# Reordering of three engines' queues in a language-model tower: segment products first, attention's second mask and output norm earlier

## The edit

No operation is added or taken away. In `prepare`, TensorE runs the segment products of groups 0 and 1 before the first bias sums. In `attend`, GpSimd runs the output norm of tile n-3 before the residual adds of tile n-4 and both residual adds before the norm of q and k. In the diff a word such as `vaug` stands for the unchanged instruction that writes it. The vector engine runs, after the first mask: low half of `op`, first table product, sums of squares, second table product, second mask, the two rotation adds, `vaug`, `fpad`, `og`, and the state's update at the end of the step instead of the next step's start. The lists of the scalar engine and, in `attend`, of TensorE stay as they were.

```diff
@@ prepare, tensor @@
+            def segments(i):
+                pe.wait_ge(s.h_ok, prev(i, 2))
+                for k in range(2):
+                    mm = pe.matmul(bank[k][:, 0:2 * D], hotT[:, i * P:(i + 1) * P],
+                                   v.segw[:, 2 * k:2 * k + 2, :].rearrange("s b d -> s (b d)"),
+                                   start=True, stop=True)
+                mm.then_inc(s.seg_mm, 1)
             def step(tile, n):
-                if tile(0):
...
+                if n == 0:
+                    segments(0)
+                    segments(1)
+                elif n >= 2 and tile(0):
+                    segments(n)
@@ attend, gpsimd: order of one step @@
-                x1buf(4); oms, orn(3); kcol, ms, rn(0); hbuf(4)
+                oms, orn(3); x1buf(4); hbuf(4); kcol, ms, rn(0)
@@ attend, vector @@
-                if tile(3):
-                    dve.wait_ge(s.a_past, done(n))
-                    dve.tensor_tensor(kept, kept, stmp[:]...).then_inc(s.a_state, 1)
                 if tile(2):
                     n, b, i = tile(2)
                     mask(n, 0)
+                if tile(3):
+                    n, b, i = tile(3)
+                    dve.wait_ge(s.a_ohi, done(n))
+                    dve.scalar_tensor_tensor(op[:, 1, :], on[:], orn[:, 0:1], op[:, 0, :],
+                                             ALU.mult, ALU.subtract).then_inc(s.a_olo, 1)
                 if tile(1):
                     dve.wait_ge(s.a_qn, done(n))
-                    dve.tensor_tensor(t1[:], qn[:], table(0), ALU.mult).then_inc(s.a_t1, 1)
-                    dve.tensor_tensor(qn[:], qn[:], table(1), ALU.mult).then_inc(s.a_t2, 1)
+                    dve.tensor_tensor(t1[:], qn[:], table(i, 0), ALU.mult).then_inc(s.a_t1, 1)
+                if tile(0):
+                    dve.wait_ge(s.a_sq, done(n))
+                    dve.tensor_reduce(ssum[:], ...).then_inc(s.a_sum, 1)
+                if tile(1):
+                    dve.tensor_tensor(qn[:], qn[:], table(i, 1), ALU.mult).then_inc(s.a_t2, 1)
+                if tile(2):
+                    mask(tile(2)[0], 1)
+                if tile(1):
                     dve.wait_ge(s.a_t1, done(n))
                     dve.wait_ge(s.a_t2, done(n))
...
-                if tile(0): ssum
-                if tile(3): op[:, 1, :]
-                if tile(2):
-                    mask(tile(2)[0], 1)
+                if tile(0): vaug
                 if tile(1): fpad
-                if tile(0): vaug
                 if tile(0): og
+                if tile(2):
+                    dve.wait_ge(s.a_past, done(n))
+                    dve.tensor_tensor(kept, kept, stmp[:]...).then_inc(s.a_state, 1)
                 if tile(2): den, rden, on
```

More of the change, by code:

```diff
@@ L951, in step @@
             def step(tile):
[L952 to L957, removed]
                 if tile(3):
@@ L965, in step @@
                     pool.tensor_tensor(orn[:], oms[:], v.neghalf[:, 0:1], ALU.pow).then_inc(s.a_orn, 1)
+                if tile(4):
+                    n, b, i = tile(4)
+                    pool.wait_ge(s.a_upd, done(n))
+                    xr = row(v.x1buf, n)
+                    pool.tensor_tensor(xr, xr, upd[:], ALU.add).then_inc(s.a_x1, 1)
+                if tile(4):
+                    n, b, i = tile(4)
+                    wait_alone(pool, s.a_x1, done(n))
+                    hr = row(v.hbuf, n)
+                    pool.tensor_tensor(hr, hr, row(v.x1buf, n), ALU.add).then_inc(s.a_hx, 1)
                 if tile(0):
@@ L977, in step @@
                     pool.tensor_tensor(rn[:], ms[:], v.neghalf[:, 0:NQ], ALU.pow).then_inc(s.a_rn, 1)
[L978 to L983, removed]
             pipeline(pool, step)
@@ L1156, in mask, with table @@
                                       ALU.mult).then_inc(s.a_mask, 1)
+            def table(i, k):
+                return v.rope[:, k, :, bass.ds(i, 1), :].broadcast_to([P, 2, H, DH])
             def step(tile):
-                if tile(3):
-                    n, b, i = tile(3)
-                    dve.wait_ge(s.a_past, done(n))
-                    kept = state[:, b, :, 0:DV]
-                    dve.tensor_tensor(kept, kept, stmp[:].rearrange("p (h d) -> p h d", d=DV),
-                                      ALU.add).then_inc(s.a_state, 1)
                 if tile(2):
@@ L1193, in step @@
                     dve.wait_ge(s.a_qn, done(n))
-                    def table(k):
-                        return v.rope[:, k, :, bass.ds(i, 1), :].broadcast_to([P, 2, H, DH])
-                    dve.tensor_tensor(t1[:], qn[:], table(0), ALU.mult).then_inc(s.a_t1, 1)
-                    dve.tensor_tensor(qn[:], qn[:], table(1), ALU.mult).then_inc(s.a_t2, 1)
+                    dve.tensor_tensor(t1[:], qn[:], table(i, 0), ALU.mult).then_inc(s.a_t1, 1)
+                if tile(0):
+                    n, b, i = tile(0)
+                    dve.wait_ge(s.a_sq, done(n))
+                    dve.wait_ge(s.a_ms, done(n) - 1)
+                    dve.tensor_reduce(ssum[:], sq[:].rearrange("p (h d) -> p h d", d=DH),
+                                      AX.X, ALU.add).then_inc(s.a_sum, 1)
+                if tile(1):
+                    n, b, i = tile(1)
+                    dve.tensor_tensor(qn[:], qn[:], table(i, 1), ALU.mult).then_inc(s.a_t2, 1)
+                if tile(2):
+                    mask(tile(2)[0], 1)
+                if tile(1):
+                    n, b, i = tile(1)
                     dve.wait_ge(s.a_t1, done(n))
@@ L1208, in step @@
                     n, b, i = tile(0)
[L1209 to L1217, removed]
-                if tile(2):
-                    mask(tile(2)[0], 1)
+                    dve.wait_ge(s.a_vo, done(n))
+                    dve.wait_ge(s.a_o, done(n) - NB)
+                    dve.tensor_tensor(vaug[:, b, :, 0:DH], VO[:, 0:D].rearrange("p (h d) -> p h d", d=DH),
+                                      v.gates[:, bass.ds(n, 1), :].rearrange("p o (h u) -> p (o h) u", u=1)
+                                      .broadcast_to([P, H, DH]), ALU.mult).then_inc(s.a_vaug, 1)
                 if tile(1):
@@ L1228, in step @@
                     n, b, i = tile(0)
[L1229 to L1236, removed]
                     dve.wait_ge(s.a_tanh, done(n))
@@ L1239, in step @@
                                              ALU.add, ALU.mult).then_inc(s.a_og, 1)
+                if tile(2):
+                    n, b, i = tile(2)
+                    dve.wait_ge(s.a_past, done(n))
+                    kept = state[:, b, :, 0:DV]
+                    dve.tensor_tensor(kept, kept, stmp[:].rearrange("p (h d) -> p h d", d=DV),
+                                      ALU.add).then_inc(s.a_state, 1)
                 if tile(2):
```

## The computation

```python
h = segm_table[seg] + pos + token_table[ids]                 # preparation
x = layernorm(h)
latent = silu(rmsnorm(x) @ w_comp)
q, k, v = split(latent @ w_qkv)                              # 12 heads of 16
q_f, k_f = elu(rope(rmsnorm(q))) + 1, elu(rope(rmsnorm(k))) + 1
# linear attention: sums over the past, kept as a state, and a masked product inside a tile
out = (q_f . cumsum(k_f v gate dt / df) * df) / clip(q_f . cumsum(k_f dt / df) * df)
x = x + (rmsnorm(out) @ w_proj) * silu(latent @ w_outgate)
h = h + x + (silu(rmsnorm(x) @ w1) * (rmsnorm(x) @ w2)) @ w3
h = h + mixture_of_16_experts(layernorm(h))                  # top 3 and one shared
```

## Baseline

| what | value |
|---|---|
| median time | 1019.05 us |
| profiled execution, its own time | 1016.75 us |
| its span | 1014.8 us |
| TensorE busy | 820.1 us (81%) |
| vector engine busy | 741.5 us (73%) |
| GpSimd busy | 682.9 us (67%) |
| scalar engine busy | 585.6 us (58%) |
| granted clock, 250 to 340 us | 1.00 |
| start of `den` in two successive tiles | 341.29 and 350.10 us |
| vector engine busy, 50 to 100 us | 49.17 us |

### Its profile

The page is one execution under the profiler, slowest core; times in us unless marked ns, Lnnn a source line. Parts: engine busy times, 40 slices in busy tenths (PEclk is TensorE's granted clock), DMA queues, the critical chain, the costliest instruction groups (busy, mean ns, idle before and its releaser), DMA issues. The chain is left out here.

```text
span 1014.8 us, 25383 instructions
## 1 busy us (share of the span) xinstructions
PE 820.1 (81%) x7323; PEld 585.3 (58%) x7323; DVE 741.5 (73%) x2381; ACT 585.6 (58%) x1327; POOL 682.9 (67%) x928
## 2 busy tenths in 40 slices
PE   2998448888888988749889883689999999999762
PEld 1565337777777777625655552556666666666541
DVE  4599748888888888635788776677876776777872
ACT  2487724444444444356656643377777777777881
POOL 6688057777777777420477767547788777777795
PEclk9999859999999999959999995799999999999995
DMA  8971000000000000010122325445454555541772
GB/s 149 274 190 32 2 1 2 1 2 2 2 2 1 3 2 2 1 48 22 64 104 89 125 110 150 153 90 107 109 104 113 118 115 115 115 96 41 215 215 69
DMA packets 130969, 80.09 MB, mean 79 GB/s; under 512 B 87386, under 2 KB 124854, under 8 KB 130838
## 3 DMA queue, kind: packets, MB, share of 16 engines
q1 hardware_dynamic: 118490, 51.84, 20.9%
q0 software_dynamic: 11488, 26.56, 9.3%
q10 hardware_dynamic: 860, 0.08, 0.1%
HBM read 26.92 MB, written 32.83 MB: 59 GB/s over the span
## 5 line engine op out<-in xcount | busy, mean ns | idle before, releaser
L2095 PE MATMUL bank<-W,hT 128*128 (+1 forms) x1278 | 134.9, 251 | 27.6 <-ACT hT L2147 11.0
L2095 PEld LDWEIGHTS bank<-W,hT 128*128 128x128 f16 x1278 | 100.1, 99 | 75.4 <-issue 37.4
L2347 DVE BATCH_NORM_STATS2 est<-h 128x6 f32<-128x384 f32 x142 | 79.3, 558 | 79.4 <-ACT h L2139 77.4
L2004 POOL DMA_INDIRECT y_tok<-y,dest_i x110 | 119.6, 1087 | 23.3 <-issue 20.6
L977 POOL TENSOR_TENSOR rn<-ms,neghalf 128x24 f32<-128x24 f32 x32 | 133.4, 4168 | 2.7
L2082 PE MATMUL bank<-W,exT 128*128 (+1 forms) x590 | 120.4, 336 | 7.1 <-issue 4.0
L1315 POOL DMA_INDIRECT x_rows<-xp,slot_i x96 | 96.3, 1003 | 33.9 <-issue 26.4
L2139 ACT ACTIVATE h<-bank 128x384 f32<-128x384 f32 x142 | 69.5, 489 | 48.8 <-PE bank L2082 47.4
L2000 POOL TENSOR_TENSOR ers<-eva,neghalf 128x1 f32<-128x1 f32 x142 | 83.3, 586 | 11.9 <-POOL eva L1992 0.2
L2147 ACT ACTIVATE hT<-bank 128x384 f16<-128x384 f16 x142 | 69.5, 489 | 37.3 <-PE bank L2115 32.4
L1496 PE MATMUL bank<-xnT,w 96*128 96x512 f16 x384 | 87.9, 388 | 2.0 <-ACT xnT L1469 2.0
(11 more groups left out here) (322 smaller groups left out, 1971.4 us busy)
## 6 DMA issues: line engine op xcount, KB each, us to landing
x1buf<-y_tok SPq DMA_DIRECT2D x32, 288.0 KB, 3.8
x_rows<-xp SPq DMA_DIRECT2D x8, 512.0 KB, 2.9
W<-in_L_ffn_fc_w SPq DMA_DIRECT2D x14, 288.0 KB, 6.0
out<-hbuf SPq DMA_DIRECT2D x32, 96.0 KB, 2.2
W<-in_L_ffn_fc_w SPq DMA_DIRECT2D x14, 192.0 KB, 5.3
W<-in_L_ffn_fc_w SPq DMA_DIRECT2D x28, 96.0 KB, 5.5
x_rows<-zero SPq DMA_DIRECT2D x16, 128.0 KB
exT<-x_rows SPq DMA_TRANSPOSE x118
```

The lines of the kernel that those rows point to most:

```text
L2004: pool.indirect_dma_start(v.y_tok, bass.IndirectOffsetOnAxis(ap=dest_i[:, k:k + 1], axis=0), y[:, k % 4, :], None).then_inc(e_out[k % 4], 16)
L2095: mm = pe.matmul(YP[m][:, 0:D], hT[:, m, a, c * P:(c + 1) * P], w[:, b, c, :], start=(j == 0 and c == 0), stop=(j == 2 and c == FK - 1))
L2347: dve.bn_stats(st[:, m, :], h[:, m, :]).then_inc(s.e_st, 1)
```

## Measured

The kernel now needs 1.4% more time.

The change makes the kernel slower: 1031.99 us median (1029.76 to 1034.76, 4 runs) against 1019.04 us (1017.16 to 1020.07, 4 runs), a ratio of 1.0135 with the 95% interval 1.0109 to 1.0161. The profiled execution took 1031.39 us, its span is 1029.3 us against 1014.8 us before.

A forecast was written before the change was run, and what follows sets the result against it. The prediction took attention's 8.81 us tile to be set by a ring through the vector engine, TensorE and scalar engine. It summed 1019 + 7 (attention) - 2.5 (preparation) to 1023.5 us, range 1018.5 to 1027.5 us.

The forecast's parts named there:

- The second mask would start earlier but the exponential behind the rotation adds would delay outT: Attention: mask near 346.35 instead of 346.96, but copy of outT near 349.2 instead of 348.97; 0.2 to 0.25 us more per tile.
- The earlier norm on GpSimd and the earlier low half of op only make room: Attention: these two moves were said not to shorten the engine cycle that sets the 8.81 us tile.
- this ring: Attention's tile-setting cycle: second mask, output product, scalar copy of output, TensorE's turn, vector divisions and first mask; 8.81 us.
- The preparation gives back about 2.5 us: Preparation: second group's segment products come earlier, gaining one product pair, 2.9 us, counted as 2.5 us after losses.
- 31 tile steps at the steady price: Attention: 0.2 to 0.25 us more per tile over about 31 tile steps, 6 to 8 us.
- The other side: Scalar queue overlaps more tightly; outT 0.3 us earlier per tile, preparation gives 2.9 us: about 1007 us; chance of faster 0.17.

## Looking back

### Why the prediction had the direction right and missed the size

The change made the kernel 1.35% slower, 1031.99 us against 1019.04 us. The prediction said slower, 1023.5 us with a range of 1018.5 to 1027.5 us; the measured time lies above the range.

**The main cause.** In attention one tile took 9.32 us instead of 8.81 us, in nearly all of 31 tile steps: 14.3 us between the first and the last tile's divisions (`den`). The scalar engine copies the attention output to SBUF as outT; this copy starts 8.20 us after a tile's divisions instead of 7.68 us, and this 0.52 us is the whole growth. Two causes make it up, 0.25 us and 0.26 us: with the second one removed alone the period was 9.06 us.

1. (0.25 us, what is left after the earlier mask's gain.) The rotation adds of q and k now stand behind the second mask on the vector engine, so the scalar engine's exponential starts at 6.99 us of the tile instead of 5.06. Its list runs exponential, copy of oT (the turned `op`), tanh, copy of outT, so the early output product that the early mask brings (its end at 7.27 us) waits 0.93 us in that queue. Moving the copy of oT ahead of the exponential, and nothing else, took the changed kernel to 1016.27 us and the period to 8.84 us; that is more than the 0.25 us, as the earlier mask's gain then comes through. By the rows about 0.13 us of the 0.25 us is another thing: the sums of squares, now ahead of the rotation, wait for their input. That was not isolated.
2. (0.26 us.) The low half of `op` on the vector engine now runs beside GpSimd's second residual add and takes 0.81 us instead of 0.41 us (medians of 32), ahead of everything that leads to the second mask. Putting that add back at the end of GpSimd's step, and nothing else, gave 1023.56 us and a period of 9.06 us. With both edits the period was 8.57 us and the kernel took 1010.74 us.

Putting the rotation adds back ahead of the second mask is no way to the same gain: the mask then comes late again, and the period falls by 0.10 us only (9.22 us; with the residual add late too, 8.95 against 9.06 us). The early mask together with the scalar engine's old order costs more than the late mask.

Point by point:

- *The second mask would start earlier but the exponential behind the rotation adds would delay outT by 0.2 to 0.25 us per tile.* Right, and right in size where it is seen alone: with the residual add moved back and the low half of `op` fast again, the mask starts 5.09 us after the divisions (5.06 forecast, 5.67 before) and the period is 9.06 us, 0.25 us over the 8.81 us before. That this kernel took 1023.56 us, the forecast to 0.1 us, is partly luck: in its profiled execution attention cost 5.5 us more from the first divisions to the last, where 7 us were forecast, and the first came 1.8 us later than before, where a gain of 2.5 us was forecast.
- *The earlier norm on GpSimd and the earlier low half of op only make room; they do not shorten this ring.* This is the step that failed. They lengthen it. The new order put a GpSimd add of two SBUF tensors (0.59 us) exactly beside a vector instruction that reads two SBUF tensors, and that instruction doubled: 0.26 us per tile, 8.4 us of the kernel, the distance from the forecast to the result. The prediction priced this change at nothing, with each instruction at its old duration, and did not ask what would run beside it. The Trainium skill states the mechanism ("SBUF — State Buffer", section "SBUF: two separate sides"): the two engines share a port pair as an exclusive lock, which a vector instruction with two SBUF inputs also needs against a GpSimd instruction that reads SBUF. The trace agrees as to these two, with 0.41 us grown to 0.81 us, and back to 0.41 us with the add moved.
- *The preparation gives back about 2.5 us.* Right in size when made alone: with the segment products alone the kernel took 1016.31 us against 1018.86 us, 2.5 us with an interval of 1.3 to 5.4 us. In the changed kernel it did not arrive: its first divisions come at 156.3 us, before at 156.1 us. What held the gain down was in part other than forecast, where only the order of TensorE's work was counted: the vector engine's wait of 9.19 us disappeared, but the weights of the second pair (1.87 us of wait) and the third group's tokens (5.97 us) then ended last.
- *31 tile steps at the steady price.* Nearly complete; the last step but one took 8.73 us instead of 9.92 us, which gave 1.2 us back, for a reason not looked into. What the sum left out is attention's filling: from its first matmul to the first tile's divisions it took 30.0 us instead of 26.5 us in the profiled executions, and this ate what the preparation had won. Half of it, 1.75 us, arises at the second tile, where the vector engine now waits for the squares before it rotates; all six kernels with the sums of squares in that place have it, and the one with the new preparation and the old attention has not. The rest goes with TensorE's granted clock, at 0.50 until 158.8 us, where before it was 1.00 from 152.0 us on; why it rose later is open.
- *The other side, about 1007 us if the output product's lead came through to outT.* It did not come through, because of the scalar engine's order. With that order changed and the residual add late it did, 1010.74 us.

### What to carry to other kernels

Where engines run their lists in order, moving an instruction forward on one engine moves others back, and what they feed may stand in a third engine's queue ahead of the very result that was hurried: follow both, and change the orders together. After a reorder, look also at which SBUF-to-SBUF instructions of the vector engine and of GpSimd now run side by side; an instruction off the critical path on GpSimd can double one on it.

### What the runs showed of the hardware

- Which of the two engines loses depends on how their starts lie. In two steps of the changed kernel the low half of `op` on the vector engine started 0.18 us before the GpSimd add, where in the others that ran beside it the starts were at most 0.03 us apart. Timeline of both engines in the first of the two:

```profile
179.13 0.42 DVE L1194 SCALAR_TENSOR_TENSOR op<-on,orn,op 128x192 f16<-128x192 f32 x1
179.31 0.69 POOL L975 TENSOR_TENSOR hbuf<-hbuf,x1buf 128x192 f32<-128x192 f32 x1
179.47 0.95 DVE L1200 TENSOR_TENSOR t<-qn,rope 128x384 f32<-128x384 f32 x1
```

The low half kept its 0.42 us and the add took 0.69 us instead of 0.59 us; the next vector instruction with two SBUF inputs then took 0.95 us instead of 0.55 us. The 0.40 us was lost all the same, one instruction later.
- GpSimd's power instruction of q and k takes 4.17 us and reads SBUF, yet in the changed kernel both rotation adds, which read two SBUF tensors, run inside it at 0.34 and 0.35 us, as fast as without it. Where an add overlapped the start of the power instruction (the kernel with the rotation adds first), it took 0.39 us and the power instruction 4.34 us. The low half of `op` lost 0.40 us beside an add whose row is 0.59 us long. The Trainium skill ("SBUF — State Buffer", section "SBUF: two separate sides") says that the lock is held for the whole instruction; these rows do not bear that out for the power instruction, and the measurement decides.
- With the rotation adds first, TensorE's granted clock fell to 0.50 (1.2 GHz) four times in the steady part of attention, at tiles whose work was the same as that of their neighbours. In each tile of that kernel TensorE waited 1.1 us for the second mask. In the changed kernel the waits were 0.35 us there and 0.88 us for oT, and with the residual add late as well as the rotation adds first it was 0.85 us for the mask; neither trace has such a fall in the steady part. Each fall cost 1.4 us, so that a kernel with a shorter period (9.22 against 9.32 us) took 2.6 us longer from the first tile's divisions to the last. What made the clock fall at these tiles and not at others is open.
